# A thirteenth state joins the mixed states, and the first group's B and C rows of each pass are spread by TensorE

### What is the reference?

```python
xm = silu(conv(un @ W_in[:, :E]) + conv_b);  z = un @ W_in[:, E:]
dbl = xm @ W_xp                                  # R + 2N columns: dt, B, C
dt = softplus(dbl[..., :R] @ W_dt + b_dt)
dA = exp(dt[..., None] * A)                      # decay,  b l e n
dBx = dt[..., None] * B[:, :, None, :] * xm[..., None]   # input, b l e n
h_t = dA_t * h_{t-1} + dBx_t                     # scan over l, per e and n
y = sum_n h * C + D * xm;  y = y * silu(z);  out = u + y @ W_out
```

### Which lines change?

State 12 moves from the split to the mixed states: its half-1 decay goes to `work` instead of a bank, its half-1 input is made by four more scales on ScalarE (slot 10) and four more transposes on TensorE instead of a GpSimd product. The scales of states 14 and 15 move by up to one slot. At the start of each pass, the four rows of the first group (B and C of states 0 and 1) are no longer stored and loaded separately: TensorE spreads each with a one-hot column of `ident` as the weights (K = 32, 128 by 512 out), and VectorE copies the bank to `bc_ring`; the other groups wait for one store of all rows. In the first chunk of each pass, silu for chunk t+1, its rows and the convolution of chunk t+2 are issued earlier, and the first scales are interleaved with the first decays.

```diff
@@ -25,7 +25,7 @@
 TURNED = (3, 6, 7, 8, 14, 15)
 
 
-MIXED = (1,)
+MIXED = (1, 12)
 
 GROUP = 2
 WRING, HRING, SRING, BRING = 8, 4, 3, 3
@@ -36,11 +36,11 @@
 
 PE_AT = dict(dbl=0, turn_rows=1, conv=((1, 0, 0), (1, 0, 1), (2, 0, 2), (2, 0, 3), (3, 1, 0), (3, 1, 1), (4, 1, 2), (4, 1, 3)),
              gate=5, step=6, turn_x=9, back=10, out=12, centre=12, var=14, first_sums=3,
-             first_rows=3, first_conv=((4, 0, 0), (4, 0, 1), (4, 0, 2), (4, 0, 3), (4, 1, 0), (4, 1, 1), (4, 1, 2), (4, 1, 3)))
-ACT_AT = dict(first_silu=2, first_rows=3, rows=0, turned_rows=1, sums=2, visit=5, leaky=9, turned_x=9, history=12, square=13, spread=13, rstd=14,
+             first_rows=1, first_conv=((2, 0, 0), (2, 0, 1), (3, 0, 2), (3, 0, 3), (3, 1, 0), (3, 1, 1), (4, 1, 2), (4, 1, 3)))
+ACT_AT = dict(first_silu=0, first_rows=1, rows=0, turned_rows=1, sums=2, visit=5, leaky=9, turned_x=9, history=12, square=13, spread=13, rstd=14,
               scaled=((0, 6, 0), (0, 6, 1), (1, 6, 2), (1, 6, 3), (1, 7, 0), (2, 7, 1), (3, 7, 2), (3, 7, 3), (3, 8, 0),
-                      (4, 8, 1), (10, 14, 0), (10, 14, 1), (11, 14, 2), (11, 14, 3), (11, 15, 0),
-                      (12, 15, 1), (12, 15, 2), (13, 15, 3), (14, 1, 0), (14, 1, 1), (14, 1, 2), (14, 1, 3), (15, 3, 0), (15, 3, 1), (15, 3, 2), (15, 3, 3)),
+                      (4, 8, 1), (10, 12, 0), (10, 12, 1), (10, 12, 2), (10, 12, 3), (11, 14, 0), (11, 14, 1), (11, 14, 2),
+                      (12, 14, 3), (12, 15, 0), (12, 15, 1), (13, 15, 2), (13, 15, 3), (14, 1, 0), (14, 1, 1), (14, 1, 2), (14, 1, 3), (15, 3, 0), (15, 3, 1), (15, 3, 2), (15, 3, 3)),
               visit_scaled=((8, 2), (8, 3)))
 DVE_AT = dict(first_normed=1, step_x=8, gated=11, residual=13, statistics=14, normed=15)
 SP_AT = dict(store_bc=4, load_x=5)
@@ -104,7 +104,7 @@
 
         consts, filled = sem("consts"), sem("filled")
         x_loaded = [sem(f"x_loaded{b}") for b in range(NB)]
-        names = """weights_loaded small_loaded folded diagonals first_stored columns_ordered a_ready bn_stat bn_agg bn_ln_done bn_rstd bn_part
+        names = """weights_loaded small_loaded folded diagonals first_spread first_copied columns_ordered a_ready bn_stat bn_agg bn_ln_done bn_rstd bn_part
             leaky_done centred squares_ready var_ready var_ln rstd_ready history_ready normed_ready
             bias_ready bias_added conv_ready0 conv_ready1 xm_ready0 xm_ready1 z_ready0 z_ready1 zs_ready0 zs_ready1
             dbl_ready rows_ready step_ready0 step_ready1 soft_done0 soft_done1 dt_ready0 dt_ready1 dtx_made dtx_turned
@@ -251,6 +251,8 @@
             at = t % 2 * CH + k
             return un[:, at:at + CH]
 
+        first_bank = dtx_bank, prep[1], ring[2], prep[0]
+
         def bc_loaded(g):
 
             return S[f"bc_loaded{g % BC_SLOTS}"], OPEN + 16 * (g // BC_SLOTS + 1)
@@ -348,14 +350,6 @@
                 def store_bc(t):
 
                     sp.wait_ge(S["rows_ready"], OPEN + t + 1)
-                    if t in FIRST:
-                        sp.dma_start(bc_dram[t % 2][:, 0:BC_ROWS, :].rearrange("k r c -> r k c"),
-                                     xp_rows[0:BC_ROWS, :].rearrange("r (o c) -> r o c", o=1)
-                                     .to_broadcast([BC_ROWS, BC_COPIES, CH])).then_inc(S["first_stored"], 16)
-                        sp.dma_start(bc_dram[t % 2][:, BC_ROWS:DT_ROW, :].rearrange("k r c -> r k c"),
-                                     xp_rows[BC_ROWS:DT_ROW, :].rearrange("r (o c) -> r o c", o=1)
-                                     .to_broadcast([DT_ROW - BC_ROWS, BC_COPIES, CH])).then_inc(S[f"bc_stored{t % 2}"], 16)
-                        return
                     if t >= 2:
                         for i in range(BC_SLOTS):
                             sp.wait_ge(*bc_loaded((t - 1) * BC_GROUPS - 1 - i))
@@ -367,7 +361,7 @@
 
                     g = t * BC_GROUPS + i
                     if i == 0 and t in FIRST:
-                        sp.wait_ge(S["first_stored"], OPEN + 16 * (stage_of(t) + 1))
+                        return
                     if i == (1 if t in FIRST else 0):
                         sp.wait_ge(S[f"bc_stored{t % 2}"], OPEN + 16 * (t // 2 + 1))
                     if g >= BC_SLOTS:
@@ -481,6 +475,22 @@
                         last = mm(prep[1][0:ROWS, :], w_xp[:, h, :], xm[:, t % 4, h, :],
                                   start=h == 0, stop=h == HALVES - 1)
                     last.then_inc(S["dbl_ready"], 1)
+
+                def first_rows(t, r):
+
+                    if r == 0:
+                        pe.wait_ge(S["zs_ready1"], OPEN + t + 1)
+                        pe.wait_ge(S["rows_ready"], OPEN + t + 1)
+                    if r == 2:
+                        pe.wait_ge(S["zs_ready0"], OPEN + t + 1)
+                    if r == 3:
+                        pe.wait_ge(S["normed_ready"], OPEN + t + 1)
+                    mm(first_bank[r][:, :], ident[0:DT_ROW, r:r + 1].to_broadcast([DT_ROW, P]), xp_rows[0:DT_ROW, :],
+                       start=True, stop=True).then_inc(S["first_spread"], 1)
+
+                def first_copied(s, r):
+
+                    pe.wait_ge(S["first_copied"], OPEN + s * BC_ROWS + r + 1)
 
                 def step(t, h):
 
@@ -625,13 +635,16 @@
                     dbl(t0, end)
                     for h in range(HALVES):
                         step(t0, h)
-                    for k in range(TAPS):
-                        conv(t0 + 1, 0, k)
-                    turn_rows(t0, end)
+                    for r in range(BC_ROWS):
+                        first_rows(t0, r)
                     for i in range(2):
                         turn_x(t0, i)
-                    for k in range(TAPS):
-                        conv(t0 + 1, 1, k)
+                    first_copied(s, 2)
+                    turn_rows(t0, end)
+                    for h in range(HALVES):
+                        for k in range(TAPS):
+                            conv(t0 + 1, h, k)
+                    first_copied(s, 3)
                     centre(t0 + 2)
                     var(t0 + 2)
                     for q in range(COUNT[s]):
@@ -692,7 +705,7 @@
 
                         act.wait_ge(S[f"bc_stored{(t - 1) % 2}"], OPEN + 16 * ((t - 1) // 2 + 1))
                         if t in SECOND:
-                            act.wait_ge(S["first_stored"], OPEN + 16 * (stage_of(t) + 1))
+                            act.wait_ge(S["first_spread"], OPEN + BC_ROWS * (stage_of(t) + 1))
                         act.wait_ge(S["step_ready1"], OPEN + t)
                         act.wait_ge(S["brow_turned"], OPEN + t)
                     act.copy(xp_rows[:, :], prep[1][0:ROWS, :]).then_inc(S["rows_ready"], 1)
@@ -891,20 +904,21 @@
                         silu_z(t0, h)
                     rows(t0)
                     soft_visit(t0)
-                    turned_rows(t0)
                     decays(t0, 0)
+                    act.wait_ge(S["first_copied"], OPEN + s * BC_ROWS + 1)
                     spread(t0)
                     for i in range(2):
                         turned_x(t0, i)
+                    turned_rows(t0)
                     half_decay(t0, 0)
                     for n in range(1, DECAYS_AHEAD):
                         decays(t0, n)
+                        for at, of, b in AT["scaled"]:
+                            if at > of and of == n:
+                                scale(t0, n, b)
                     history(t0 + 2)
                     square(t0 + 2)
                     rstd(t0 + 2)
-                    for at, n, b in AT["scaled"]:
-                        if at > n:
-                            scale(t0, n, b)
                     for q in range(COUNT[s]):
                         ssm(s, q)
                     keep(t0 + COUNT[s] - 1, N // GROUP - 1)
@@ -1045,8 +1059,15 @@
                     for h in range(HALVES):
                         dve.tensor_scalar(D_diag[:, h, :], ident[:, :], channel_col(2, t0, h), None,
                                           ALU.mult).then_inc(S["diagonals"], 1)
-                    for h in range(HALVES):
-                        step_x(t0, h)
+                    for r in range(BC_ROWS):
+                        if r == 2:
+                            for h in range(HALVES):
+                                step_x(t0, h)
+                        dve.wait_ge(S["first_spread"], OPEN + s * BC_ROWS + r + 1)
+                        dve.tensor_copy(spread_row(t0, r), first_bank[r][:, :]).then_inc(S["first_copied"], 1)
+                    for r in range(BC_ROWS):
+                        dve.wait_ge(S["first_copied"], OPEN + s * BC_ROWS + r + 1)
+                    dve.sem_inc(bc_loaded(t0 * BC_GROUPS)[0], 16)
                     product(t0, 0)
                     for q in range(COUNT[s]):
                         ssm(s, q)
```

### Where does the old version spend its time?

One profiled execution on the slowest core, in us unless ns is written; L12 is line 12 of the kernel. 1 busy time (PEld: TensorE's weight loads), 2 busy tenths in 40 slices (PEclk: granted clock), 3 DMA queues, 4 the chain that ended last, 5 costly groups with the idle time before them and its releaser, 6 DMA issues. The chain is left out here.

```text
span 2539.4 us, 35805 instructions; the slowest of 8 cores (2529.6 to 2539.4 us)
## 1 busy us (share of the span) xinstructions
PE 2103.9 (83%) x10569; PEld 1330.7 (52%) x10569; DVE 2191.0 (86%) x2426; ACT 2045.9 (81%) x3966; POOL 1960.8 (77%) x1034
## 2 busy tenths in 40 slices
PE   3788888888888888888888888767888876899999
PEld 1455555555555555555555555544555555544432
DVE  4699999999999999999999999974999999277774
ACT  2889998999899899989998998847989985466660
POOL 0699999999999999999999999973999999200000
PEclk9799999999999999999999999988999998999998
DMA  5666767766776677677766776736666664000000
GB/s 157 149 157 161 165 152 162 169 161 158 166 166 154 160 169 169 154 161 168 169 153 159 168 166 153 165 75 128 154 158 167 159 152 106 9 0 1 1 1 17
DMA packets 80132, 337.55 MB, mean 133 GB/s; under 512 B 10668, under 2 KB 12868, under 8 KB 58948
## 3 DMA queue, kind: packets, MB, share of 16 engines
q1 hardware_dynamic: 79940, 335.26, 56.9%
HBM read 292.24 MB, written 42.99 MB: 132 GB/s over the span
## 5 line engine op out<-in xcount | busy, mean ns | idle before, releaser
L1097 POOL TENSOR_TENSOR hc<-work,bc_ring 128x1024 f32<-128x1024 f32 x640 | 1510.0, 2372 | 93.0 <-DVE work L966 87.1
L966 DVE TENSOR_TENSOR_SCAN work<-work,kept,bank 128x512 f32<-128x512 f32 x805 | 1001.1, 1263 | 78.9 <-issue 78.9
L536 PE MATMUL bank<-ident,hc 128*128 128x128 f32 x5120 | 678.5, 280 | 150.8 <-POOL hc L1097 147.5
L536 PEld LDWEIGHTS bank<-ident,hc 128*128 128x128 f32 x5120 | 589.0, 144 | 239.8 <-POOL hc L1097 190.4
L762 ACT ACTIVATE work<-dt_s,A_s 128x512 f32<-128x512 f32 x920 | 624.4, 714 | 1.6 <-POOL hc L1097 1.1
L1087 POOL TENSOR_TENSOR bp<-dtx,bc_ring 128x512 f32<-128x512 f32 x360 | 462.6, 1285 | 70.8 <-DMA bc_ring<-bc_rows_dram 68.3
L747 ACT ACTIVATE scaled<-dtx_T,B_T 128x256 f32<-128x256 f32 (+1 forms) x1120 | 480.3, 485 | 0.0
L521 PE MATMUL bank<-ident,scaled 128*128 128x128 f32 x2080 | 307.0, 282 | 138.2 <-DVE work L966 99.5
L521 PEld LDWEIGHTS bank<-ident,scaled 128*128 128x128 f32 x2080 | 240.1, 144 | 308.5 <-ACT scaled L747 185.6
L966 DVE TENSOR_TENSOR_SCAN work<-bank,kept,bp 128x512 f32<-128x512 f32 x315 | 399.4, 1268 | 0.0
L772 ACT ACTIVATE bank<-dt_s,A_s 128x512 f32<-128x512 f32 x360 | 244.6, 679 | 83.5 <-DVE work L966 82.5
(11 more groups left out here) (191 smaller groups left out, 2227.1 us busy)
## 6 DMA issues: line engine op xcount, KB each, us to landing
bc_ring<-bc_rows_dram SPq DMA_DIRECT2D x160, 1024.0 KB, 7.6
bc_ring<-bc_rows_dram SPq DMA_DIRECT2D x80, 768.0 KB, 7.0
bc_ring<-bc_rows_dram SPq DMA_DIRECT2D x80, 512.0 KB, 5.0
bc_rows_dram<-xp_rows SPq DMA_DIRECT2D x38, 1024.0 KB, 7.5
XS<-in_x_dram SPq DMA_DIRECT2D x32, 256.0 KB, 7.6
work<-in_x_dram SPq DMA_DIRECT2D x2, 2048.0 KB, 19.4
XO<-in_x_dram SPq DMA_DIRECT2D x1, 2048.0 KB, 9.8
bc_ring<-in_x_dram SPq DMA_DIRECT2D x1, 2048.0 KB, 28.2
```

What stands on the lines that cost most here:

```text
L536: last = mm(y_bank[h][:, b * P:(b + 1) * P], hc[:, g % HRING, h, b * P:(b + 1) * P], ident[:, :], is_transpose=True, start=n == 0 and b == ...
L966: dve.tensor_tensor_scan(slot, decay, update, kept[:, k:k + 1] if t % NJ else zero_c, ALU.mult, ALU.add).then_inc(S["scan_done"], 1)
L1097: TT(hc[:, g % HRING, :, :], work[:, g % WRING, :, :], spread_row(t, c_row(n)).rearrange("p (o c) -> p o c", o=1).to_broadcast([P, HALVES, ...
```

### How long did it take before?

| | |
|---|---|
| median of 3 runs | 2547.65 us (2547.0 to 2547.95) |
| the profiled execution's own time | 2541.23 us |
| its span, slowest core | 2539.4 us (cores 2529.6 to 2539.4) |
| busy: DVE, PE, ACT, POOL | 86%, 83%, 81%, 77% of the span |
| DMA queue q1 | 335.26 MB, 56.9% of 16 engines |
| from 300 to 1600 us (pass 1 only) | 414 `read_out` of 16 per chunk, so 25.9 chunks of 50.2 us |
| first scan of pass 1, of pass 2 | starts at 75.20 us, at 1745.84 us |

### Faster or slower?

The kernel now needs 0.6% less time.

The changed kernel takes 0.994 of the time before, 95% interval 0.9922 to 0.9959. On 2547.65 us that is 15.3 us less (10.4 to 19.9), about 2532.4 us; the profiled execution took 2535.01 us.

What follows compares the result with a forecast made beforehand. It took a loop through VectorE, TensorE's variance and ScalarE's table visit as the bound: zero from steady chunks, 7.5 us per pass start, so 2547.65 - 15 = about 2532 us, 8 times in 10 between 2506 and 2546 us.

Steps and rivals of the forecast that it cites:

- The bound of the steady chunks: Steady chunks: a loop through VectorE's scans, TensorE's variance and ScalarE up to its table visit sets the pace, not GpSimd.
- ScalarE's added work is absorbed: Slot 10 of each steady chunk: four scales add about 1.4 us, absorbed by the 2.2 us wait for the variance.
- State 12 is worth zero: Steady chunks: taking the thirteenth state's 1.29 us per chunk from GpSimd lies outside the loop and gains zero.
- 7.5 us per pass start: Start of each of two passes: an earlier first scan and a smaller stall save 7.5 us, 15 us together.
- the first term: Pass start: replacing the first group's DRAM trip puts the first scan about 5.5 us earlier, part lost to ScalarE's limit.
- The second term: First chunk of a pass: VectorE's 7.51 us stall behind the late convolutions should shrink too.
- GpSimd as the bound: Rival, 40 chunks: GpSimd paces them, up to 1.29 us less each, 51 us more gain, near 2490 us; no separate chance.
- ScalarE's scales as a delay of the visit: Rival, 40 chunks: the added 1.4 us pushes back the visit, 56 us less the 15, near 2589 us; no separate chance.

### Why was the prediction right in its total and wrong in its parts?

**The main cause.** The kernel became 15.3 us faster (ratio 0.994, 0.9922 to 0.9959), in two parts. State 12 alone gave 7.1 us (ratio 0.9972), and all that the traces show of it lies at the end of pass 2: VectorE's add of two SBUF tiles took 3.45 to 3.64 us in the last chunk on 7 of 8 cores before, held up by an unbroken run of GpSimd products, and 0.67 us on all 8 after, since a GpSimd with less to do had a gap there. The last chunk became 2.6 us shorter, TensorE kept its full clock there on most cores, and the serial end behind the last scan went from 14.9 to 11.4 us on most cores. The pass starts alone gave 6.6 us (ratio 0.9974), and that comes from the earlier slots for silu, rows and convolutions, not from the spread rows: with only the slots moved, the mean span over undisturbed halves of the chip (four cores, each with a mean granted clock of 0.957 or more) was 11.6 us below that of the kernel before, with all of the start changes 4.8 us.

**The bound of the steady chunks: right.** The prediction held that GpSimd only looks like the bound and that a loop through the variance and ScalarE's work up to its table visit closes the chunk. The chunk of pass 1 stayed at 50.3 us with GpSimd relieved by 1.28 us. A needless 1.28 us table load on ScalarE between variance and visit made it 51.69 us; the same load behind the visit, one slot behind the new scales, left it at 50.31 us.

**ScalarE's added work is absorbed: right.** 1.4 us of scales per chunk had been set against a wait of 2.2 us. Over the whole kernel ScalarE's busy time rose by 51.7 us (2045.9 to 2097.6). Its waits for the variance fell from 83.4 to 53.8 us and those ahead of its half decays from 83.5 to 65.4 us, 47.7 us together. So the wait for the variance alone took 29.6 of it; the sum had named one of two cushions.

**State 12 is worth zero: wrong.** This step looked at the steady chunks and stopped there. The same load sits in the last chunk, where no next chunk's work runs beside it and the engines are followed by a serial end. The collision could be read from the kernel before: core 2, alone among eight, had that add at 0.89 us, and was the one whose last chunk took 26.7 us (28.5 to 29.0 on the others) and whose serial end took 11.4 us (14.9). The test of it leaves GpSimd's load as it was and takes one SBUF operand from the add: 26.3 to 26.8 us and 11.42 us on all eight cores. That kernel's timed ratio gave no verdict (1.0002, 0.9969 to 1.0035), but over the undisturbed halves its mean span was 6.1 us below that of the kernel before (7 halves against 3), as much as state 12 alone gave by the same measure (5.7 us). The test also moved the add one slot forward; a move of the slot alone wasn't tried. With four more transposes per chunk and the add as it was, the long add, the slow end and the clock of 0.962 stayed: it isn't TensorE's added work.

**7.5 us per pass start: about twice too much.** The starts were to give 15 us and gave 6.6 timed; by the traces the first scan of state 8 in the first chunk, which waits for ScalarE's table visit, came 3.3 us earlier in pass 1 and 2.4 in pass 2, and the later chunks of pass 2 handed back about 1 us. The failed step is the first term, that an earlier first scan is mostly kept. It came about 8 us earlier, more than the 5.5 predicted, and all of that went into two new waits: 4.99 us for transposes of state 1 that TensorE issues behind the next chunk's convolutions and the variance, and 4.29 us for a half decay of state 2 that ScalarE makes behind its early silu visit. ScalarE's main table visit starts about 37.4 us behind the copy of the x_proj rows before and after, and state 8 needs it. The second term, the stall behind the late convolutions, was right, and it is the gain: 7.51 us on the slowest core and 5.6 on most, it's 1.64 us after. With only the slots moved and the first scan as late as ever, state 8 came 44.9 to 46.6 us behind the rows in pass 1 (51.4 before, 48.1 in the full change), so the spread rows seem to cost some 2 us there. In the traces the spread holds back the convolutions of the next chunk on TensorE: they end 15.3 to 16.8 us behind the rows with it and 11.1 to 12.8 us without it. The spread alone, with the slots as they were, wasn't tried, so that this is its cost is a reading.

**The total.** 2532 us was predicted, and 0.994 of 2547.65 is 2532.4. That it fits is luck: two errors of nearly the same size, 8 us too much for the starts and 7 us too little for state 12, cancelled. Open is the exact size: the mean span of the cores fell by 8.5 us and the slowest core's by 6.2 in the profiled executions, and state 12 and the starts, each alone, gave 5.7 and 4.8 us by the spans of the undisturbed halves, against 10.4 to 19.9 timed. One sum of the prediction is off: GpSimd as the bound, with 51 us on top of the 15, gives about 2481 us, where it says 2490.

**The two rivals.** GpSimd as the pace of the chunks, and ScalarE's scales as a delay of the visit, both failed on the same number: with state 12 moved alone, the chunk of pass 1 stayed at 50.31 us, where the first asked for up to 1.29 us less and the second for 1.4 us more.

### What carries over to other kernels?

Before calling a change neutral because its engine has slack in the steady state, look at the last iteration and the serial end behind it, and compare the cores of one trace there: one core that does it faster points at the cause. A short instruction that takes several times its usual time with no wait in front of it may be held up by the engine beside it, as here; look at what that engine runs, and try moving one operand before moving the work. An earlier start is worth only what the first fixed appointment behind it (here ScalarE's table visit) moves with it.

### What did the runs show of the hardware?

A VectorE `tensor_tensor` on 128x512 fp32 with both inputs in SBUF took 0.67 us when it began in a gap of GpSimd's, about 1.45 us in ordinary chunks of pass 2, and up to 3.73 us beside GpSimd's products by the C rows (read-outs, 128x1024) back to back. With one input in a bank it took 0.66 to 0.70 us beside the same products. VectorE and then GpSimd in an ordinary chunk of pass 2, kernel before, core 3:

```profile
2099.99 1.46 DVE L987 TENSOR_TENSOR XO<-XO,XS 128x512 f32<-128x512 f32 x1
```

```profile
2099.62 1.28 POOL L1087 TENSOR_TENSOR bp<-dtx,bc_ring 128x512 f32<-128x512 f32 x1
2100.86 2.80 POOL L1097 TENSOR_TENSOR hc<-work,bc_ring 128x1024 f32<-128x1024 f32 x1
```

Here the add waits out the half product and gets in ahead of the read-out, which then shows 2.80 instead of 2.37 us. The Trainium skill, "SBUF — State Buffer", section "Who interferes with whom", says that such an instruction takes its second input through the read interface that VectorE shares with GpSimd, and that the order of issue decides who blocks. The trace agrees: the one that began later waited in each of these rows.

The last chunk shows one thing more. In the 64 core traces of the eight kernels that keep this add, it met GpSimd in the middle of back-to-back read-outs 46 times (cores at a lower clock are counted here too). Five times it began 0.23 to 0.40 us before the end of the read-out at work, got in behind it, and took 0.78 to 0.95 us; core 2 of the kernel before is one of them. 41 times it began 0.39 to 0.88 us before that end, did not get in there, waited out the next read-out too, and took 3.25 to 3.73 us. So between like instructions back to back VectorE may wait for more than the instruction at work. That next read-out was each time the last that GpSimd had an input for, so how long the wait could grow isn't shown.

In the kernel before, on all seven cores with the long add (about 3.5 us instead of 0.67), TensorE's clock fell to its half level, 1.2 GHz, for 10.2 us beginning 0.4 to 0.8 us behind the last scan, and the serial work behind the scan took 3.5 us longer. On core 3, TensorE had been busy for 0.23 us of the 2 us before that scan's end, and not at all from there until the clock fell. On the core with the short add, and on all eight cores with the add through a bank, the clock did not fall there. The add isn't all that decides it: after the change, one core with the add at 0.67 us had a half-level stretch of 3.4 us there and a serial end of 13.1 us. In the third to fifth chunk of pass 2 the place of such a stretch was worth 0.6 us per chunk (50.9 or 51.5 us).
